# Graph network kernel: VectorE's register loads and the next group's first comparisons change places in its step

**Profiler page.** How to read it: one execution, slowest core, us unless ns; L and a number is a source line. 1 busy time by engine, 2 the same in 40 slices (tenths; PEclk the granted TensorE clock), 3 DMA queues, 4 the chain that set the end, 5 groups by cost and what they waited for, 6 DMA issues and landing times.

```text
span 1104.6 us, 26821 instructions
## 1 busy us (share of the span) xinstructions
PE 918.8 (83%) x5791; PEld 417.9 (38%) x5791; DVE 961.8 (87%) x2538; ACT 737.6 (67%) x3059; POOL 786.8 (71%) x813
## 2 busy tenths in 40 slices
PE   5888888888788888888888888888888888888858
PEld 2333333333343333333333333333333333333338
DVE  7888998898898898889889888988898888898964
ACT  4576677667667766766776776677667667667740
POOL 2777777777777777777777777777777777777700
PEclk9999999999999999999999999999999999999988
DMA  4111111111111111111111111111111111111001
GB/s 95 16 20 20 17 19 18 18 17 19 18 17 19 19 18 18 19 19 16 19 19 17 18 19 19 17 18 19 18 18 19 18 17 19 18 17 19 16 4 19
DMA packets 69132, 21.74 MB, mean 20 GB/s; under 512 B 53806, under 2 KB 67104, under 8 KB 69104
## 3 DMA queue, kind: packets, MB, share of 16 engines
q0 software_dynamic: 25792, 13.26, 8.1%
q1 hardware_dynamic: 43312, 8.15, 4.1%
HBM read 20.52 MB, written 0.81 MB: 19 GB/s over the span
## 4 chain that ended last, share of the span: by engine, by line
POOL 66%; issue 25%; PE 3%; DVE 2%; DMA 1%; POOLq 1%; ACT 1%; DVEq 0%; SPq 0%; ACTq 0%
POOL h_src L364 66%; PE ps L549 2%; DMA h_table<-counts 0%; PE ps L470 0%; DMA h_src<-h_table,idx_sb 0%; DMA counts<-x 0%; POOLq L362 0%; ACT lhs L628 0%; PE ps L447 0%; POOLq L370 0%; POOLq L361 0%; POOLq L274 0%; ACT hot L611 0%; DVE hot L804 0%; DMA idx_sb<-src 0%
## 5 line engine op out<-in xcount | busy, mean ns | idle before, releaser
L364 POOL DMA_INDIRECT h_src<-h_table,idx_sb x806 | 785.9, 975 | 263.2 <-issue 241.4
L470 PE MATMUL ps<-work,hot 128*40 128x280 f32 x1616 | 244.7, 425 | 2.0 <-ACT hot L618 0.6
L447 PE MATMUL ps<-w_sb,y 64*128 64x256 f32 x1616 | 218.6, 392 | 0.0
L460 PE MATMUL ps<-hot 128*128 128x300 f16 x808 | 156.1, 295 | 70.6 <-ACT shared L640 69.2
L611 ACT ACTIVATE hot<-iota_w,cur 128x40 f32<-128x40 f32 x808 | 200.1, 329 | 0.0
L839 DVE TENSOR_TENSOR work<-ps,lhs 128x768 f32<-128x768 f32 x202 | 192.8, 955 | 0.9 <-PE ps L447 0.9
L846 DVE TENSOR_TENSOR work<-ps,lhs 128x768 f32<-128x768 f32 x202 | 191.6, 949 | 0.0
L628 ACT ACTIVATE lhs<-h_src,sh_sb 128x32 f32<-128x32 f32 x808 | 181.9, 307 | 0.0
L582 ACT ACTIVATE y<-ps,b_sb 128x256 f32<-128x256 f32 x202 | 84.8, 471 | 121.5 <-PE ps L403 121.5
L447 PEld LDWEIGHTS ps<-w_sb,y 64*128 64x128 f32 x1616 | 158.8, 194 | 16.7
L637 ACT CAST counts<-ps 128x275 f32 x404 | 161.2, 399 | 4.9 <-PE ps L460 3.4
(11 more groups left out here) (109 smaller groups left out, 809.6 us busy)
## 6 DMA issues: line engine op xcount, KB each, us to landing
h_src<-h_table,idx_sb POOLq DMA_INDIRECT x806
packed<-rad SPq DMA_DIRECT2D x101, 32.0 KB, 1.7
idx_sb<-src SPq DMA_DIRECT2D x101, 4.0 KB, 1.7
sh_sb<-sh SPq DMA_DIRECT2D x101, 16.0 KB
counts<-src SPq DMA_DIRECT2D x1, 404.0 KB, 3.3
counts<-dst SPq DMA_DIRECT2D x1, 404.0 KB, 4.3
counts<-first SPq DMA_DIRECT2D x1, 404.0 KB, 5.6
h_table<-counts SPq DMA_DIRECT2D x1, 400.0 KB, 5.5
```

The costliest lines, as they stand in the source:

```text
L364: nc.gpsimd.indirect_dma_start(h_src[:, slot, t, :], None, h_table, bass.IndirectOffsetOnAxis(ap=idx_sb[:, slot, t:t + 1], axis=0)).then_i ...
L447: m = nc.tensor.matmul(tpw_ps[:, half, t * NTP:(t + 1) * NTP], y2[q, slot % 2, edges:edges + P], w3_sb[q, :], start=False, stop=(k == 1))
L460: m = nc.tensor.matmul(cnt_ps[:, pair % 2, :], oh_a[:, half, t % TH, :], oh_k[:, half, t % TH, :], start=(t % 2 == 0), stop=(t % 2 == 1))
L470: m = nc.tensor.matmul(agg_ps[t % 2 * UPPER:t % 2 * UPPER + WG, :], oh_w[:, t, :], terms[:, t, :], start=(t < 2), stop=(t >= TG - 2))
```

**Old kernel.**

| what | value |
|---|---|
| median of 3 runs (lowest, highest) | 1105.53 us (1103.14, 1105.99) |
| profiled execution: own time, span | 1106.38 us, 1104.6 us |
| PE, PE weight load | 918.8 us (83%), 417.9 us (38%) |
| DVE | 961.8 us (87%) |
| ACT | 737.6 us (67%) |
| POOL | 786.8 us (71%), 806 gathers |
| mean granted TensorE clock | 0.968 of full speed |

**Reference program.**

```python
def _L0_gnn_ref(h, edge_index, edge_sh, edge_radial, n_atoms, W1, b1, W2, b2, W3, b3, Ws, Wv):
    ...
    x = jax.nn.silu(edge_radial @ W1 + b1)
    x = jax.nn.silu(x @ W2 + b2)
    tpw = x @ W3 + b3
    ...
    m0 = ALPHA * (jnp.einsum('eu,euw->ew', hs_e * sh0[:, None], W00) + INV_SQRT3 * jnp.einsum('eui,ei,euw->ew', hv_e, sh1, W110))
    m1 = ALPHA * (jnp.einsum('eu,ei,euw->ewi', hs_e, sh1, W01) + jnp.einsum('eui,euw->ewi', hv_e * sh0[:, None, None], W10))
    messages = jnp.concatenate([m0, m1.reshape(-1, 3 * MUL)], axis=-1)
    agg = jax.ops.segment_sum(messages, dst, num_segments=n_atoms) / np.sqrt(AVG_NEI)
    ...
    return h_self + agg

h = jnp.maximum(_layernorm(x, axis=-1), 0.0)
x = x + _L0_gnn_ref(h, edge_index, edge_attr_4, edge_attr_8, 3125, ...)
h = jnp.maximum(_layernorm(x, axis=-1), 0.0)
x = x + _L1_gnn_ref(h, src, dst)   # mean of h[src] over the edges of each dst
```

**Modification.** In each step VectorE's loads of its registers move behind the `current` copy and the comparisons of the group's second half. The next group's first-half comparisons move from ahead of the scalar sums to between the next group's product with the direction and its dots; only in step 99 do they stay ahead of the scalar sums. The scalar sums now come ahead of the addition to the aggregate.

```diff
@@ -896,16 +896,16 @@
 
             def step(g, slot, use, first_step, last):
 
+                if not last:
+                    if not first_step:
+                        dve.wait_ge(places_ready, 2 * g - 1)
+                    current(g + 1, slot + 1)
+                lanes_and_keys(g, 1, first_step)
                 if first_step:
                     late, now, before = None, bases_of(mybir.EngineType.DVE, 0, 2), None
                 else:
                     bases = bases_of(mybir.EngineType.DVE, 4 * g - 4, 6)
                     late, now, before = bases[2:4], bases[4:], bases[0]
-                if not last:
-                    if not first_step:
-                        dve.wait_ge(places_ready, 2 * g - 1)
-                    current(g + 1, slot + 1)
-                lanes_and_keys(g, 1, first_step)
                 def late_counts(k):
                     if k % 2 == 0:
                         add_shared(g - 1, 2 + k // 2, late[k // 2])
@@ -924,14 +924,17 @@
                     if k == 0 and not first_step:
                         reduce_aggregate(g - 1)
                 products(g, slot, 1, first_step, others)
-                if not last:
+                next_is_last = isinstance(g, int) and g == GROUPS - 2
+                if next_is_last:
                     lanes_and_keys(g + 1, 0, False)
+                scalar_sums(g, 1)
                 if not first_step:
                     add_aggregate(g - 1, before)
-                scalar_sums(g, 1)
                 vector_part(g, slot, 1)
                 if not last:
                     vector_times_direction(g + 1, (slot + 1) % 4, use + (slot == 3), False)
+                    if not next_is_last:
+                        lanes_and_keys(g + 1, 0, False)
                     dots(g + 1, slot + 1, first_step)
 
             def only_messages(g, slot, use, first_step, last):
```

**Estimate beforehand.** The prediction took GpSimd's gathers to bound the changed kernel, with VectorE waiting for them. A period of 10.34 us against 10.18 adds 16 us over 98 groups, giving 1121 us, range 1088 to 1138.

**Outcome.** Slower: a run takes 0.91% more time than it did.

The changed kernel takes 1112.57 us (median of 5 runs, 1111.70 to 1116.04) against 1103.14 us (5 runs, 1101.34 to 1105.99): ratio 1.0091, 95% interval 1.0067 to 1.0114. It is slower by 9.4 us. The profiled execution took 1112.22 us, with a span of 1110.3 us.

The account below looks back on a forecast made before the run.

Parts of the forecast that it names:

- Hidden loads, no gain: VectorE's register loads: most of 0.9 us a group is hidden, but gathers set the period and VectorE waits for the sources.
- Rule of the delay: Gathers starting inside a VectorE operation: each grows by the rest of that operation less about 0.12 us.
- Direction and size: Whole kernel: slower by 16 us over 98 groups, 1121 us; slower by over 0.3% had a chance of 0.57.
- delay by collisions: Gathers in the loop: 0.45 us in most groups, perhaps 0.1 in each round's first, mean 0.36.
- Where the collisions fall: Gather starts after a group's last gather: 3.74 (costs 0.08), 5.07 (0.24) and 7.81 inside the addition (0.13 us).
- VectorE paces, and each collision pushes GpSimd back into step: Steady loop before the change: both engines keep about 10.18 us a group, though eight undisturbed gathers take 9.98.
- The other side: Comparisons fall between gathers, period 9.98, 20 us won, 1086 us; faster by over 0.3% had a chance of 0.31.
- The last groups: End of the kernel: the last groups keep their order and give nothing but a microsecond.

**Why the prediction was right in its direction and cause, and where it missed.**

The main cause: GpSimd's 806 gathers run one behind the other without a gap, so what they lose is lost to the kernel, and a gather that starts inside an operation of VectorE with two inputs in SBUF is held until that operation has ended, now and then until the next such one has. Before, VectorE's own work was the longer chain and the collisions held the gathers back to it; the change hides 0.9 us a group of that work and lays VectorE's operations differently against the gathers, which with their collisions are now the longer chain. By the traces the gathers lose 33.8 us, nearly all to such collisions, where they lost 25.2, their last one ends 7.7 us later, and the kernel takes 1112.57 us instead of 1103.14. The experiments show that it is the collisions. With the comparisons and an addition replaced by reductions of nearly equal length that read one SBUF tensor, the changed kernel took 1094.0 us, and a kernel that only moves the loads 1091.7 where it took 1155.4 without the replacements; the gathers' own busy time fell by 18.0 and 63.1 us in these two.

- Hidden loads, no gain: right. The prediction said that VectorE's 0.9 us a group of load time would be hidden and come back as a wait for the gathered rows. Its idle time of 91.7 us ahead of `current` went, and 102.1 us of waiting for the sources appeared at the direction product.
- Rule of the delay: right for the single collision. The prediction took a gather's growth as the rest of the VectorE operation less 0.12 us. In the changed kernel a gather that started at 652.83, in comparisons that ended at 653.74, took 1.73 us, which is 0.94 + 0.91 - 0.12. Which operation's end counts, where two follow each other, the rule does not say. The Trainium skill (SBUF — State Buffer, Who interferes with whom) says that a VectorE instruction with two SBUF inputs contends with a GpSimd instruction that reads SBUF, and that this contention is an exclusive lock. The trace agrees for the comparisons, the addition, the direction product and the small product of 96 elements (0.24 us and more): held gathers are let go within 0.02 us of the end of such an operation. It does not for an addition of 25 elements (0.26 us), beside which no gather in the trace of before grew by more than 0.03 us.
- Direction and size: the prediction put +16 us on its base of 1105.5 and said 1121; measured was +9.4 on 1103.1, inside its range of 1088 to 1138. The mis-sized term is the delay by collisions. The prediction had it rise from 0.20 us a group (10.18 less 9.98) to 0.36, by 0.16; the traces, start of the run included, have 0.25 (25.2 us over 101 groups) and 0.33 (33.8 us), a rise by 0.09 a group or 8.6 us. The period of a group went from 10.20 to 10.29 us, where the prediction had 10.18 to 10.34.
- Where the collisions fall: half wrong. Two gathers a group were to start inside comparisons of keys, for 0.08 and 0.24 us; by the prediction's own rule and its ends of 3.9 and 5.4 these are 0.04 and 0.21. (Its eight gathers of 9.98 come to 10.00 as the sum is written; the 9.98 is what gathers of 0.943 with gaps of 0.305 give.) The comparisons ended 0.1 and 0.2 us earlier than laid out (663.89 and 665.25, which is 3.80 and 5.16 us after the group's last gather, instead of 3.9 and 5.4), and most gathers just missed them. Instead gathers started in VectorE's multiplication of the gathered rows by the directions (6.2 us in all), which was counted as harmless though it too has two inputs in SBUF. The addition in the scalar sums was hit as said (10.1 us against 7.2).
- "VectorE paces, and each collision pushes GpSimd back into step", of the kernel before: the trace bears it out. VectorE waited for gathered rows once in the whole run, for 0.3 us, and took 10.00 to 10.05 us a group 60 times and 10.51 to 10.55 in one group of four, against 9.98 for eight undisturbed gathers. The collisions add what the gathers lack: in a group of the second kind one gather took 1.35 us and one 1.07 instead of 0.94, and 9.98 + 0.41 + 0.13 is 10.52. In 83 groups the distance from the last gather to the direction product was the same to 0.02 us. The old order with the replacements ran at 1090.1 us, but they shortened VectorE's own work as well, by 0.17 to 0.19 us a group, so that run is no test of it.
- The other side, with all collisions gone and 1086 us, was near what can be had: the kernels with the replacements reached 1090 to 1094, with some collisions left. The change did not get near it, since nothing in it makes the comparisons avoid the gathers.
- The last groups were to give a microsecond; from the end of the last gather to the end of the span it was 54.0 us before and 52.0 after.

That the outcome was so small is luck of the phase. The move of the loads alone costs 52 us (1155.4), that of the comparisons alone 37 us (1140.7), and one more reduction of 0.33 us a group, put where VectorE waits 1.0 us anyway, costs the changed kernel 30 us (1142.8). TensorE's waits for ScalarE and VectorE's for TensorE also changed with the order, and so did TensorE's mean granted clock (0.968 before, 0.95 changed), but the time does not follow them: the loads-alone order kept 36 us of waits for TensorE with the replacements and ran at 1091.7 us at a clock of 0.933.

**What to carry to other kernels.**

When GpSimd issues indirect gathers back to back and paces the kernel, compare each gather's length with its shortest one and look which VectorE operation was running at its start: the excess is a term of the time. Moving an operation on VectorE, even into idle time, then changes the time by where its two-input SBUF operations fall against the gathers, so test halves of a change together as well as apart, and count a hidden wait as a gain only if the gathers keep their length. The gain to look for is the shape of the operations, since one-input operations of nearly the same length in place of the comparisons and the addition gave up to 64 us back; here they left out part of the result, and a form that keeps it was not tried.

**What the runs showed of the hardware.**

- A gather held by one two-input operation is sometimes held through the next when no gap lies between them (1.59 us instead of 0.94 with the loads alone moved, 1.73 in the changed kernel): 31 times in five kernels, against 476 times when it was let go at the end of the first. What decides is open.
- The addition of 25 elements (L877, 0.26 us), which also has both inputs in SBUF, held nobody: in the trace of before 165 gathers started within it and were 0.001 us longer on the mean. It is not the duration alone that counts, as the product of 96 elements (L868, 0.24 us) did hold gathers.
- VectorE can set the pace of a chain of gathers that never has to wait for one of its semaphores: the kernel before kept the distance of the two engines to 0.02 us in 83 groups, by collisions alone.
- The other way round a gather held VectorE by hundredths of a microsecond at most. In the kernel before, the first-half comparison started 0.13 to 0.16 us after the small addition ahead of it in the 82 groups in which a gather had started 0.14 us before the comparison, and 0.10 to 0.12 in 17 others.
